# First adjacency matrix by chunks of 128 rows from two queues, row sums on ScalarE and VectorE, and low parts moved between two epilogues, in a fused GCN and graph attention kernel

### Which function is being tuned?

```python
deg = jnp.sum(adj, axis=-1)
dinv = jnp.power(deg + EPS, -0.5)
adj_norm = dinv[:, :, None] * adj * dinv[:, None, :]
# three layers: h = act(einsum(adj_norm, h) @ W + b) + h
h = jnp.einsum('bnd,ed->bne', x, W_w) + W_b
e = jnp.einsum('bjl,bkl->bjk', h @ A, h)
e = e + jnp.swapaxes(e, 1, 2)
attention = jax.nn.softmax(jnp.where(adj > 0, e, NEG), axis=1) * adj
h_prime = jax.nn.relu(jnp.einsum('bij,bjk->bik', attention, h))
coeff = jnp.concatenate([x, h_prime], axis=-1) @ gate_w + gate_b
return coeff * x + (1.0 - coeff) * h_prime
```

### What was edited?

The first adj is loaded in 16 chunks of 128 full rows; each chunk is four transfers of one quadrant of 512 columns, two from SyncE's queue and two from ScalarE's. The constants are issued behind the second chunk, and x behind the ninth, from both queues. VectorE turns a chunk and sums a fourth of its rows, ScalarE sums three fourths, and one matmul with the matrix `same_row` adds the quadrants and gives the degrees; the sums on GpSimd, the matmuls with ones and the diagonal passes go. The weights' transposes and products stand ahead of that matmul on TensorE. In layers 1 and 2 the low part of the first unit comes ahead of the splits of x, and that of the second unit ahead of the second epilogue, instead of both behind it.

```diff
--- before.py
+++ after.py
@@ -41,9 +41,14 @@
 NV = (N // ROWS) * G
 PER_J = N // ROWS
 NSTG = 3
-FIRST = 2
+FIRST_ROWS = 128
+NFIRST_CHUNKS = N // FIRST_ROWS
+FB = FIRST_ROWS // C
+TURNED_A_CHUNK = NV // NFIRST_CHUNKS
 NFIRST = 6
-WEIGHTS_V = 9
+CONST_V, X_V, WEIGHTS_V = 2, 9, 9
+SP_QUADRANTS, ACT_QUADRANTS = (0, 1), (2, 3)
+ACT_AHEAD = NFIRST - 1
 RINGC = 3
 DEG_PARTS = 2
 PART = N // DEG_PARTS
@@ -204,9 +209,8 @@
         h_rows = sb("h_rows", [P, T, P], F32, ring0 + 2 * N * 4)
         stage0 = place(NSTG * NB * P * 4)
         stage = [sb(f"stage{s}", [P, NB, P], F32, stage0 + s * NB * P * 4) for s in range(NSTG)]
-        first = [sb(f"first{i}", [P, FIRST * NB, P], F32, at)
+        first = [sb(f"first{i}", [P, FB, N // Q], F32, at)
                  for i, at in enumerate([blk[1], blk[2], blk[3], ring0 + N * 4, ring0 + 2 * N * 4, stage0])]
-        pair_sum = sb("pair_sum", [P, N], F32, blk[0])
         pieces = [ring0 + s * N * 4 for s in range(RINGC)] + [stage0, place(N * 4)]
         a_hi = [sb(f"a_hi{s}", [P, Q, 2 * P], F32R, at) for s, at in enumerate(pieces)]
         a_lo = [sb(f"a_lo{s}", [P, Q, 2 * P], F32R, at + HALF * 4) for s, at in enumerate(pieces)]
@@ -216,8 +220,9 @@
 
         mask = [sb("mask0", [P, N], U8, pair0), sb("mask1", [P, N], U8, pair1)]
         h_in = [sb(f"h_in{s}", [P, P], F32, place(P * 4)) for s in range(2)]
-        ones = sb("ones", [P, P], F32, top[0] - 2 * P * 4)
-        diag = sb("diag", [P, T, Q, C], F32, ring0 + 2 * N * 4)
+        same_row = sb("same_row", [P, P], F32, top[0] - 2 * P * 4)
+        row_pair = sb("row_pair", [P, 2, C], F32, top[0] - P * 4)
+        row_sums = sb("row_sums", [P, N // C], F32, pair1)
         h_norm = [sb(f"h_norm{s}", [P, P], F32, place(P * 4)) for s in range(2)]
         w_sb = sb("w_sb", [P, L, P], F32, place(L * P * 4))
         ww_g = sb("ww_g", [P, W1G], F32, place(W1G * 4))
...
...
@@ -344,10 +350,10 @@
         OUT_INC = 16 * Q * len(OUT_PARTS)
 
 
-        def load_x(sp, b, half):
+        def load_x(eng, b, half, quadrants=range(Q)):
             t0, t1 = half * T // 2, (half + 1) * T // 2
-            for q in range(Q):
-                sp.dma_start(feat[q * C:(q + 1) * C, t0:t1], node_rows(x[b], q, t0, t1)).then_inc(s_x[half], 16)
+            for q in quadrants:
+                eng.dma_start(feat[q * C:(q + 1) * C, t0:t1], node_rows(x[b], q, t0, t1)).then_inc(s_x[half], 16)
 
         def load_rows(sp, b):
 
@@ -358,20 +364,16 @@
                 sp.dma_start(deg_rows[d % ROW_BUFS][:], adj[b + 1, t * P:(t + 1) * P, h * PART:(h + 1) * PART]
                              ).then_inc(s_rows[d % ROW_BUFS], 16)
 
-        def first_part(v):
-
-            J, r = v // (PER_J // FIRST), v % (PER_J // FIRST)
-            return J * TG, slice(r * FIRST * ROWS, (r + 1) * FIRST * ROWS)
-
-        def load_first(sp, v):
+        def load_first(eng, v, quadrants):
 
             if v >= NFIRST:
-                sp.wait_ge(s_turned, FIRST * (v - NFIRST + 1))
-            t, rows = first_part(v)
-            for q in range(Q):
-                col = q * (N // Q) + t * C
-                src = adj[0, rows, col:col + P].rearrange("(n c) j -> c n j", c=C)
-                sp.dma_start(first[v % NFIRST][q * C:(q + 1) * C], src).then_inc(s_first[v % NFIRST], 16)
+                eng.wait_ge(s_turned, TURNED_A_CHUNK * (v - NFIRST + 1))
+                eng.wait_ge(s_sum_act, v - NFIRST + 1)
+                eng.wait_ge(s_sum_dve, v - NFIRST + 1)
+            rows = slice(v * FIRST_ROWS, (v + 1) * FIRST_ROWS)
+            for q in quadrants:
+                src = adj[0, rows, q * (N // Q):(q + 1) * (N // Q)].rearrange("(n c) j -> c n j", c=C)
+                eng.dma_start(first[v % NFIRST][q * C:(q + 1) * C], src).then_inc(s_first[v % NFIRST], 16)
 
         def load_stage(sp, b, k, v):
 
@@ -597,13 +599,25 @@
                     dinv_by_node(act, b + 1, t - DINV_AT)
 
 
+        def first_sums(act, v):
+
+            act.wait_ge(s_first[v % NFIRST], 16 * Q * (v // NFIRST + 1))
+            if v >= 2:
+                act.wait_ge(s_sum_act, v - 1)
+            scrap = (ps_z[1], ps_z[2], ps_z[3]) if v % 2 == 0 else (bank(2), bank(3), ps_z[0])
+            for n in range(FB - 1):
+                last = nc.scalar.activation(scrap[n], first[v % NFIRST][:, n], ACT.Copy,
+                                            accum_out=row_sums[:, v * FB + n:v * FB + n + 1])
+            last.then_inc(s_sum_act, 1)
+
         def turn_first(dve, v):
 
-            t, rows = first_part(v)
             dve.wait_ge(s_first[v % NFIRST], 16 * Q * (v // NFIRST + 1))
-            dst = adj_t[:, t:t + TG, rows].rearrange("p t (n r) -> p t n r", r=C)
-            src = first[v % NFIRST][:].rearrange("p n (t c) -> p t n c", t=TG)
-            nc.vector.transpose(dst, src).then_inc(s_turned, FIRST)
+            dst = adj_t[:, :, v * FIRST_ROWS:(v + 1) * FIRST_ROWS].rearrange("p t (n r) -> p t n r", r=C)
+            src = first[v % NFIRST][:].rearrange("p n (t c) -> p t n c", c=C)
+            nc.vector.transpose(dst, src).then_inc(s_turned, TURNED_A_CHUNK)
+            nc.vector.reduce_sum(row_sums[:, v * FB + FB - 1:v * FB + FB], first[v % NFIRST][:, FB - 1],
+                                 axis=mybir.AxisListType.X).then_inc(s_sum_dve, 1)
 
         def turn(dve, k, v):
 
@@ -622,15 +636,12 @@
 
         def first_degrees(dve):
 
-
-            dve.wait_ge(s_paired, NV // FIRST)
-            dve.wait_ge(s_ident, 1)
-            row = ps_all[:].rearrange("p (q t c) -> p t q c", q=Q, c=C)
-            for t in range(T):
-                nc.vector.tensor_tensor_reduce(
-                    out=diag[:, t], in0=row[:, t], in1=ident.rearrange("p (q c) -> p q c", q=Q), scale=1.0,
-                    scalar=EPS, op0=ALU.mult, op1=ALU.add, accum_out=deg[:, t:t + 1]).then_inc(s_newton0, 1)
-            dve.wait_ge(s_newton0, T)
+            dve.wait_ge(s_summed, 1)
+            for q in range(Q):
+                part = slice(q * C, (q + 1) * C)
+                nc.vector.tensor_scalar(deg[part], ps_z[0][part, q * T:(q + 1) * T], EPS, None,
+                                        ALU.add).then_inc(s_newton0, 1)
+            dve.wait_ge(s_newton0, Q)
             dve.sem_inc(s_dsum, 1)
 
         def newton_step(dve, k, i):
@@ -746,8 +757,11 @@
                 else:
                     if since == 0:
                         epilogue(dve, b, layer - 1, 0)
+                        make_lo(dve, b, u)
                         for t in range(TG):
                             split_x_lo(dve, b, layer, t)
+                    if since == 1:
+                        make_lo(dve, b, u)
                         epilogue(dve, b, layer - 1, 1)
                     if since in EPILOGUE_AT:
                         epilogue(dve, b, layer - 1, 2 + EPILOGUE_AT.index(since))
@@ -755,7 +769,7 @@
                         split_x_lo(dve, b, layer, since - SPLIT_AT + TG)
                 if u + 1 < NU and HI_ON_DVE[u + 1]:
                     make_hi_dve(dve, b, end, u + 1)
-                if SPLIT_UNIT[u]:
+                if SPLIT_UNIT[u] and (layer == 0 or since >= 2):
                     make_lo(dve, b, u)
             for g in range(G):
                 epilogue(dve, b, L - 1, g)
@@ -1028,8 +1042,8 @@
 
         @block.sync
         def _(sp):
-            for v in range(NV // FIRST // 2 + 1):
-                load_first(sp, v)
+            for v in range(CONST_V):
+                load_first(sp, v, SP_QUADRANTS)
             sp.dma_start(raw_ww[:], W_w).then_inc(s_const, 16)
             sp.dma_start(raw_a[:], A).then_inc(s_const, 16)
             for i, w in enumerate((W1, W2, W3)):
@@ -1040,15 +1054,26 @@
             sp.dma_start(ww_g[:, P:W1G], gate_w[0:P]).then_inc(s_const, 16)
             sp.dma_start(ident_g[:, P:W1G], gate_w[P:2 * P]).then_inc(s_const, 16)
             sp.dma_start(gb[:], gate_b.partition_broadcast(P)).then_inc(s_const, 16)
-            for v in range(NV // FIRST // 2 + 1, NV // FIRST):
-                load_first(sp, v)
-            sp.wait_ge(s_paired, NV // FIRST)
-            load_x(sp, 0, 0)
-            load_x(sp, 0, 1)
+            for v in range(CONST_V, NFIRST_CHUNKS):
+                if v == X_V:
+                    load_x(sp, 0, 0, SP_QUADRANTS)
+                    load_x(sp, 0, 1, SP_QUADRANTS)
+                load_first(sp, v, SP_QUADRANTS)
+            sp.wait_ge(s_sum_act, NFIRST_CHUNKS)
+            sp.wait_ge(s_sum_dve, NFIRST_CHUNKS)
             graphs(sp, sync_layers, sync_attention, sync_end)
 
         @block.scalar
         def _(act):
+            for v in range(ACT_AHEAD):
+                load_first(act, v, ACT_QUADRANTS)
+            for v in range(NFIRST_CHUNKS):
+                first_sums(act, v)
+                if v + ACT_AHEAD == X_V:
+                    load_x(act, 0, 0, ACT_QUADRANTS)
+                    load_x(act, 0, 1, ACT_QUADRANTS)
+                if v + ACT_AHEAD < NFIRST_CHUNKS:
 ```

(59 more changed lines are left out.)

### What does the profiler show before the change?

One profiled execution on the slowest core, in us unless ns is written; L12 is line 12 of the kernel. 1 busy time (PEld: TensorE's weight loads), 2 busy tenths in 40 slices (PEclk: granted clock), 3 DMA queues, 4 the chain that ended last, 5 costly groups with the idle time before them and its releaser, 6 DMA issues.

```text
span 2335.2 us, 26268 instructions
## 1 busy us (share of the span) xinstructions
PE 2209.4 (95%) x8422; PEld 1477.8 (63%) x8422; DVE 1838.2 (79%) x2755; ACT 1580.6 (68%) x2414; POOL 603.7 (26%) x231
## 2 busy tenths in 40 slices
PE   5799999999999999999999999999999999999997
PEld 2367665776666765766657766576666776567754
DVE  3578789877797788987889867988779778898754
ACT  0278675877758777686776867678675877655474
POOL 2101271013600155001630126201370015500164
PEclk9899999999999999999999999999999999999999
DMA  9725385533754358452774537554385534830001
GB/s 199 144 73 171 86 177 132 179 129 99 170 143 164 127 127 173 125 171 103 159 161 141 167 91 165 139 168 146 91 179 126 180 122 121 174 88 1 25 23 42
DMA packets 382296, 303.83 MB, mean 130 GB/s; under 512 B 25680, under 2 KB 349392, under 8 KB 382160
## 3 DMA queue, kind: packets, MB, share of 16 engines
q1 hardware_dynamic: 364880, 294.29, 48.1%
q10 hardware_dynamic: 17280, 7.87, 1.5%
HBM read 276.89 MB, written 25.17 MB: 129 GB/s over the span
## 4 chain that ended last, share of the span: by engine, by line
PE 79%; DVE 12%; SPq 3%; issue 2%; ACT 1%; POOL 1%; DMA 1%; DVEq 0%; POOLq 0%; ACTq 0%
PE ps_z L977 17%; PE ps_z L865 12%; PE ps_z L872 10%; PE ps_z L874 10%; PE ps_z L876 10%; PE ps_e L961 4%; PE ps_e L963 4%; PE ps_e L965 4%; DVE a_lo L671 4%; PE ps_e L887 3%; SPq L374 3%; DVE adj_t L615 2%; DVE prob L799 2%; PE ps_z L936 1%; PE ps_e L935 1%
## 5 line engine op out<-in xcount | busy, mean ns | idle before, releaser
L671 DVE TENSOR_TENSOR a_lo<-adj_t,a_hi 128x1024 fp32r<-128x1024 f32 x576 | 696.2, 1233 | 93.9 <-ACT a_hi L477 92.1
L477 ACT ACTIVATE a_hi<-adj_t 128x1024 fp32r<-128x1024 f32 x512 | 533.1, 1052 | 196.7 <-PE ps_z L876 195.9
L1011 POOL TENSOR_TENSOR prob<-prob,adj_t 128x2048 f32<-128x2048 f32 (+1 forms) x128 | 479.0, 3742 | 260.7 <-ACT prob L587 260.7
L977 PE MATMUL ps_z<-prob,h_norm 128*128 128x512 f32 x1024 | 459.6, 593 | 11.6 <-issue 10.4
L872 PE MATMUL ps_z<-a_hi,xs_lo 128*128 128x512 f32 x1152 | 422.7, 448 | 48.7 <-DVE a_lo L671 30.3
L874 PE MATMUL ps_z<-a_hi,xs_hi 128*128 128x512 f32 x1152 | 359.1, 393 | 0.0
L876 PE MATMUL ps_z<-a_lo,xs_hi 128*128 128x512 f32 x1152 | 355.8, 390 | 0.0
L865 PE MATMUL ps_z<-adj_t,xs_full 128*128 128x512 f32 x768 | 354.0, 592 | 0.0
L1000 POOL TENSOR_TENSOR feat<-feat,bias 128x512 f32<-128x512 f32 x32 | 59.7, 1866 | 1048.3 <-DVE xs_lo L656 1022.4
L977 PEld LDWEIGHTS ps_z<-prob,h_norm 128*128 128x128 f32 x1024 | 193.1, 190 | 215.4 <-issue 206.0
L872 PEld LDWEIGHTS ps_z<-a_hi,xs_lo 128*128 128x128 f32 x1152 | 207.1, 189 | 159.9 <-issue 124.8
(11 more groups left out here) (85 smaller groups left out, 2197.3 us busy)
## 6 DMA issues: line engine op xcount, KB each, us to landing
deg_rows<-in_adj_dram SPq DMA_DIRECT2D x224, 512.0 KB, 4.5
stage<-in_adj_dram SPq DMA_DIRECT2D x896, 128.0 KB, 3.2
first<-in_adj_dram SPq DMA_DIRECT2D x64, 256.0 KB, 7.5
feat<-in_x_dram SPq DMA_DIRECT2D x64, 128.0 KB, 3.6
x_dram<-feat SPq DMA_DIRECT2D x32, 256.0 KB, 2.3
h_dram<-h_rows SPq DMA_DIRECT2D x40, 192.0 KB, 2.1
h_in<-h_dram ACTq DMA_DIRECT2D x120, 64.0 KB, 3.2
x_back<-x_dram SPq DMA_DIRECT2D x40, 192.0 KB, 2.9
```

The lines of the kernel that those rows point to most:

```text
L477: nc.scalar.activation(a_hi[BUFFER[u]][:], half_columns(t, h), ACT.Copy).then_inc(s_hi_act, 1)
L671: nc.vector.tensor_tensor(a_lo[BUFFER[u]][:], half_columns(t, h), a_hi[BUFFER[u]][:].bitcast(F32), ALU.subtract).then_inc(s_lo, 1)
L977: last = nc.tensor.matmul(ps_z[g], h_norm[t % 2][:], natural(prob[t % RINGC][:], g), start=t == 0, stop=t == T - 1)
L1011: nc.gpsimd.tensor_tensor(r, r, adj_t[:, t, cols], ALU.mult).then_inc(s_prob, 1)
```

### What were the times without the change?

| what | before |
|---|---|
| median of 3 runs | 2336.68 us (2336.63 to 2339.92) |
| the profiled execution's own time | 2337.07 us |
| its span in the profile | 2335.2 us |
| busy: PE, DVE, ACT, POOL | 2209.4, 1838.2, 1580.6, 603.7 us |
| chain that ended last | PE 79%, DVE 12%, SyncE's DMA queue 3%, the rest below 3% each |
| loads of the first adj | 64 issues of 256 KB, median 7.5 us to landing |
| ScalarE pass over 128x1024 with row sum (L433) | mean 1049 ns |

### Faster or slower?

The kernel now needs 1.6% less time.

The changed kernel took 2301.81 us (median of 6 runs, 2299.96 to 2302.56), the kernel before 2338.30 us beside it (6 runs, 2336.63 to 2340.13). The ratio is 0.9842, with a 95% interval of 0.9831 to 0.9852: 36.5 us less. The profiled execution took 2301.39 us, its span is 2299.6 us against 2335.2.

A forecast was written before the change was run, and what follows sets the result against it. The first adj load was taken to bound the kernel up to its first real unit, then TensorE nearly everywhere except at layer boundaries. 2337 - 21 (load and tail) - 12 (boundaries) = 2304 us; predicted 2303 us, range 2286 to 2318.

The forecast's parts named there:

- the load and its tail: Up to the first unit: faster first adj load and shorter work behind it, first unit near 80 us instead of 100.6, 21 us.
- the layer boundaries: At 16 boundaries TensorE's 1.26 us wait for the first unit's low part goes; 0.75 us counted each, 12 us.
- The rate: First adj load: 2 KB packets from two queues estimated at 270 GB/s, against 215 GB/s with 512 B packets.
- The step from share to rate: First load: 270 GB/s estimated between 512 B at 215 GB/s, share above 1, and 4 KB at 202 GB/s, share 0.61.
- 3 us a chunk on VectorE: During the first load: VectorE needs about 3 us a chunk against some 4 us of DMA, so it should not bind.
- a last arrival 16 us earlier: End of the first load: 18.3 MB take about 68 us, last chunk lands near 71 us instead of 87.3.
- a tail 4.5 us shorter: From last landing to first unit, 13.3 us before: one matmul and small adds replace ones matmuls and diagonal passes, saving some 4.5 us.
- one at the fourth unit: At each layer boundary: the fourth unit's low part comes only some 0.5 us earlier, so 0.75 us a boundary is counted.
- The way to the other side: First load: two queues each writing 32 partitions together move 140 GB/s, load 131 us, kernel about 2350 us; slower given 0.03.

### Why was the prediction right in its sum and wrong in its mechanism?

**The whole.** Forecast were 2303 us (2286 to 2318), 21 us from the load and its tail and 12 from the layer boundaries. Measured were 2301.8 us, 36.5 less than before, ratio 0.9842 (0.9831 to 0.9852). In the traces 21.7 us come up to the first unit, which starts at 78.9 instead of 100.6 us, and 13.9 from there to the end. The main cause of the outcome is the faster load of the first adj matrix, whose last chunk arrives 18.2 us earlier, and it is faster because SyncE's queue writes partitions 0 to 63 while ScalarE's writes 64 to 127. The second cause is the low part made ahead of the second epilogue, worth 1.05 us at each of 16 boundaries; moved alone it took the kernel from 2338.0 to 2324.2 us. The third is the shorter work behind the last chunk, 3.5 us.

**The rate: right number, wrong reason.** The prediction argued from packets: 512 B ran at 215 GB/s, 4 KB at a lower DMA share, so 2 KB should give about 270 GB/s. The step from share to rate failed. With the 2 KB packets on one queue the rate was 224 GB/s, the last chunk arrived at 88.0 us against 87.3 before the change, and the kernel took 2317.8 us, 16.0 more than with two queues. With the old 512 B packets on two queues, each at its own half of the partitions, and nothing else changed in the kernel before, the rate was 290 GB/s, the last part arrived at 68.3 us and the kernel took 2319.1 us, 18.9 less. With the constants late, two queues that each wrote both halves of the partitions in turn ran at 240 to 274 GB/s and the kernel took 2310.9 and 2307.5 us, against 338 GB/s and 2300.3 us with a fixed half each. One queue whose transfers spread over all 128 partitions ran at 392 GB/s and gave 2290.6 us, and a second queue on top gave 2294.2. So what held the load at 215 GB/s was that each transfer wrote only 32 partitions. That one queue has only one half of the partitions in work at a time fits all these figures, but no run shows it directly. Packet size counts only once two queues run side by side: 290 GB/s with 512 B, 338 to 353 with 2 KB. The row loads with 4 KB packets, from which the prediction took its hope, were loads over 128 partitions. That sets them apart more than the packet, since 2 KB packets over 128 partitions run at 392 GB/s, and the source of the kernel before said it.

The Trainium skill, page "SBUF — State Buffer", section "Door 1: The DMA port swizzle", says that partitions 0 to 31 reach 8 of the 16 DMA ports, 0 to 63 still the same 8, and gives about 218 GB/s for 8 ports and 436 for 16. The traces come near both: 203 to 226 GB/s for one queue at 32 partitions, and 392 at 128. The Trainium skill, page "DMA: Bandwidth & Descriptors", section "Issuing engines are not separate DMA queues", says that issuing from several engines saves only issue time, since the transfers share the same DMA engines. The runs over all partitions agree: a second queue gained nothing there, 2294.2 against 2290.6 us. The runs over 32 partitions don't, and the measurement decides: a second queue at the other half took the kernel from 2317.8 to 2301.8 us.

**Why the average came out at 270 all the same.** The two queues ran at 353 GB/s side by side, but the constants, 13 small transfers behind the second chunk, cost much of that. From 12 to 20 us both queues moved 826 packets, 1.50 MB on ScalarE's and, with packets of 512 B or less, 0.38 MB on SyncE's. So SyncE's queue fell behind, ScalarE's ran to its limit and stopped, and SyncE's alone moved 212 GB/s. VectorE stood idle for 13.7 us ahead of its third chunk. 18.3 MB in 67 us, from the first packet at 1.8 to the last arrival at 69.05 us, are 273 GB/s. The forecast number was met by luck, between two speeds that the prediction had not seen. Moving the constants behind the twelfth chunk didn't help (2300.3 us): the two queues then ran at 338 GB/s from the start, and the same kind of stall, 11.7 us, stood ahead of the thirteenth chunk.

**VectorE comes near to binding.** The prediction said that 3 us a chunk on VectorE are no bound against 4 us of DMA. VectorE takes 2.8 us a chunk, and at 353 GB/s a chunk takes 3.0, so the room was 0.2 us and not 1. In the changed kernel that cost only 0.8 us, at the last chunk. With one queue over all 128 partitions, at 392 GB/s, VectorE turned seven chunks without a pause and set the pace.

**The load and the tail.** Forecast were a last arrival 16 us earlier and a tail 4.5 us shorter; measured were 18.2 and 3.5, and the two misses nearly cancel. The work behind the last chunk did become 4.2 us shorter: with one queue, where VectorE keeps up, it took 9.1 us from the last arrival to the first unit, against 13.3. In the changed kernel VectorE took the last chunk 0.8 us late, which makes it 9.85.

**The boundaries: right mechanism, 0.75 us a boundary forecast, 1.05 measured.** Between two layers, the prediction held, TensorE's wait of 1.26 us for the first unit goes, and one at the fourth unit, about 0.5 us, comes in its place. The second is 0.28 us. Reading the wait that the trace named for `z_sb` as one for the low part `a_lo` was right: it vanished with the move. 16 times 1.05 are 16.8 us, not 12. Of these 0.6 us were lost before, between the first unit and the first boundary, and about 2.2 us after, in two attention stages with a half-clock stretch that had none before the change; that leaves the 13.9 us.

**The way to the other side** was that two queues hinder each other down to 140 GB/s. They didn't: no order of quadrants tried on two queues ran under 236 GB/s in an undisturbed stretch.

### What carries over to other kernels?

A rate of some 215 GB/s that doesn't move with packet size, at a DMA share above 1, asks for a look at the partitions that a transfer writes before its packets or its queue. If the layout forces transfers onto 32 partitions, two queues that each keep to one half of the partitions give 290 to 353 GB/s here, but only while both have large packets to move. A packet of 512 B took the same turn as one of 2 KB on the other queue (826 each in 8 us), so 0.6 MB of constants held their queue for some 13 us, and moving them later only moved the stall. Where else to put them was not tried. When a load gets faster, reckon its consumer at the new rate and not at the average, and count at a boundary the second wait that the first one had hidden.

### What did the runs show of the hardware that was not expected?

Two queues that each alternate between the halves of the partitions are slower than two with a fixed half, 247 and 252 to 274 against 338 GB/s, even when they begin at opposite halves. Why isn't settled: whether the two queues come to write the same half at the same time, or something else holds them back, was not tried.

TensorE's clock. At the start of the third graph's attention TensorE waits 1.8 us for VectorE. This is the timeline there after the change, then windows around it:

```profile
803.83 0.73 PE L975 MATMUL ps_e<-ht_hi,ut_lo 128*128 128x512 f32 x2 [1.80 <-DVE columns L813]
804.40 0.68 PE L977 MATMUL ps_e<-ht_hi,ut_hi 128*128 128x512 f32 x2
804.88 1.05 PE L979 MATMUL ps_e<-ht_lo,ut_hi 128*128 128x512 f32 x2
805.74 1.05 PE L975 MATMUL ps_e<-ht_hi,ut_lo 128*128 128x512 f32 x2
```

```profile
805.00:810.00 5.00, 5.00 (x13) 3.24 (x12) 4.08 (x10) 4.00 (x5) 1.23 (x1) 0.67 1.10 229
```

Behind that wait pairs follow each other after 0.85 us instead of 0.46, at half of full speed (1.2 GHz), for 3.3 us as the window's 0.67 over 5 us makes it. The same wait of 1.80 us stands at the start of the second graph's attention before the change, where pairs stay at 0.46 and the clock at 1.00. Such a stretch stood in three attention stages before and in five after; stages with one take 214.6 to 214.8 us from the last epilogue of the second layer boundary to the next graph's first epilogue, those without 213.0 to 213.7. That is where the two steps of 0.98 and 1.24 us in the lead come from. Kernels that had the changed kernel's instructions in the layers and the attention, and differed only in the first load, had two to five of these stages: two with one queue over all partitions, five with two. So when the same instructions run is enough to change the number; what decides it in each stage stays open.

The first matmuls behind the load are slow as well. The first window is from before the change, the second from after it:

```profile
100.00:105.00 5.00, 4.40 (x11) 3.50 (x12) 4.98 (x9) 4.85 (x10) 0.00 (x0) 0.51 0.55 224
```

```profile
78.90:84.40 5.50, 5.50 (x13) 4.34 (x14) 5.50 (x8) 4.25 (x9) 0.00 (x0) 1.00 0.00 0
```

After the change TensorE had worked under 3 us in the first 78.9. Its pairs then took 0.85 us, as at 1.2 GHz, up to about 84.4 us, though the granted clock is written as 1.00 there. Before the change it had worked all through the load, and the pairs took 0.85 us from 100.6 to about 105.1 us, with 0.51 written. So after all that work the slow stretch was only about 1 us shorter, which is worth some 0.5 us (an estimate: half of it) and is about the 0.6 us that the lead lost between the first unit and the first epilogue.
